# Weights before x in a graph-attention layer's projection, and the first row maxima beside the second half of the mask

## What was changed

In `project` the two weight loads are issued ahead of the three of x. GpSimd makes the low halves of the weights first, each as soon as its high half is there, and clears K2 and sets the ones afterwards. The statistics are split: ten tiles (`FIRST_TILES`) with their variance and reciprocal deviation before the first chunk, the other sixteen within the first two chunks' low halves, their variance at the end of chunk 1 and their deviation at the start of chunk 2. In `attend` TensorE is released to the first row maxima by ScalarE's constants instead of by the last mask piece; it waits for the pieces before the first scores. The turned half of the first mask is loaded ahead of the queries of pairs 1 to 3. `mix` runs the same statistics as before, through the renamed functions.

```diff
@@ -58,6 +58,7 @@
 AT = H * DK // P
 HI, LO = 0, 1
 LOADS = ((0, 5), (5, 10), (10, CHUNKS))
+FIRST_TILES, OTHER_TILES = slice(0, 2 * LOADS[0][1]), slice(2 * LOADS[0][1], TILES)
 X_LOADS = ((0, 3), (3, 8), (8, CHUNKS))
 TURNED = 6
 
@@ -103,47 +104,43 @@
         self.moments, self.std, self.rstd, self.work = small
         self.landings, self.buffers = landings, len(turned_in)
 
-    def moments_of(self, v, loaded):
-        s, work, std, stats = self.s, self.work, self.std, self.stats
-        for (first, end), sem in loaded:
-            v.wait_ge(sem, 16)
-            for c in range(first, end):
-                for u in range(2):
-
-                    v.bn_stats(stats[:, c * 2 + u, :], self.src[:, c * 2 + u, :]).then_inc(s["stats"], 1)
-        v.wait_ge(s["stats"], TILES)
-
-
+    def stats_of(self, v, t):
+        v.bn_stats(self.stats[:, t, :], self.src[:, t, :]).then_inc(self.s["stats"], 1)
+
+    def variance(self, v, n, tiles):
+
+        s, work, stats = self.s, self.work[:, :, tiles], self.stats[:, tiles]
+        v.wait_ge(s["stats"], tiles.stop)
         m0, q0, m1, q1 = (stats[:, :, i] for i in (1, 2, 4, 5))
         v.tensor_tensor(work[:, 1, :], m0, m1, ALU.add).then_inc(s["chain"], 1)
         v.tensor_tensor(work[:, 2, :], m0, m1, ALU.subtract).then_inc(s["chain"], 1)
         v.tensor_tensor(work[:, 3, :], q0, q1, ALU.add).then_inc(s["chain"], 1)
-        v.wait_ge(s["chain"], 3)
-        v.tensor_scalar(self.moments[:, :], work[:, 1, :], 0.5, None, ALU.mult).then_inc(s["chain"], 1)
+        v.wait_ge(s["chain"], n * 12 + 3)
+        v.tensor_scalar(self.moments[:, tiles], work[:, 1, :], 0.5, None, ALU.mult).then_inc(s["chain"], 1)
         v.tensor_tensor(work[:, 4, :], work[:, 2, :], work[:, 2, :], ALU.mult).then_inc(s["chain"], 1)
         v.tensor_scalar(work[:, 0, :], work[:, 3, :], 1.0 / D, EPS, ALU.mult, ALU.add).then_inc(s["chain"], 1)
-        v.wait_ge(s["chain"], 6)
+        v.wait_ge(s["chain"], n * 12 + 6)
         v.tensor_scalar(work[:, 1, :], work[:, 4, :], 0.25, None, ALU.mult).then_inc(s["chain"], 1)
-        v.wait_ge(s["chain"], 7)
-
+        v.wait_ge(s["chain"], n * 12 + 7)
         v.tensor_tensor(work[:, 0, :], work[:, 0, :], work[:, 1, :], ALU.add).then_inc(s["moments"], 1)
-        v.wait_ge(s["std"], 1)
-        v.reciprocal(work[:, 1, :], std[:, :]).then_inc(s["chain"], 1)
-        v.wait_ge(s["chain"], 8)
-
+
+    def reciprocal_deviation(self, v, n, tiles):
+        s, work = self.s, self.work[:, :, tiles]
+        v.wait_ge(s["std"], n + 1)
+        v.reciprocal(work[:, 1, :], self.std[:, tiles]).then_inc(s["chain"], 1)
+        v.wait_ge(s["chain"], n * 12 + 8)
         v.tensor_tensor(work[:, 2, :], work[:, 0, :], work[:, 1, :], ALU.mult).then_inc(s["chain"], 1)
-        v.wait_ge(s["chain"], 9)
+        v.wait_ge(s["chain"], n * 12 + 9)
         v.tensor_tensor(work[:, 3, :], work[:, 2, :], work[:, 1, :], ALU.mult).then_inc(s["chain"], 1)
-        v.wait_ge(s["chain"], 10)
+        v.wait_ge(s["chain"], n * 12 + 10)
         v.tensor_scalar(work[:, 4, :], work[:, 3, :], -0.5, 1.5, ALU.mult, ALU.add).then_inc(s["chain"], 1)
-        v.wait_ge(s["chain"], 11)
-        v.tensor_tensor(self.rstd[:, :], work[:, 4, :], work[:, 1, :], ALU.mult).then_inc(s["chain"], 1)
-        v.wait_ge(s["chain"], 12)
-        v.sem_inc(s["xl"], 2)
-
-    def deviation(self, a):
-        a.wait_ge(self.s["moments"], 1)
-        a.activation(self.std[:, :], self.work[:, 0, :], ACT.Sqrt).then_inc(self.s["std"], 1)
+        v.wait_ge(s["chain"], n * 12 + 11)
+        v.tensor_tensor(self.rstd[:, tiles], work[:, 4, :], work[:, 1, :], ALU.mult).then_inc(s["chain"], 1)
+        v.wait_ge(s["chain"], n * 12 + 12)
+
+    def deviation(self, a, n, tiles):
+        a.wait_ge(self.s["moments"], n + 1)
+        a.activation(self.std[:, tiles], self.work[:, 0, tiles], ACT.Sqrt).then_inc(self.s["std"], 1)
 
     def centre(self, v, c, i):
         v.wait_ge(self.s["xl"], c + 1)
@@ -242,11 +239,11 @@
 
         @block.sync
         def _(sp):
+            sp.dma_start(wqk32, w_qk).then_inc(w_loaded, 16)
+            sp.dma_start(wv32, w_v).then_inc(w_loaded, 16)
             for (first, end), loaded in zip(LOADS, x_loaded):
                 tiles = slice(2 * first, 2 * end)
                 sp.dma_start(x_all[:, tiles, :], x.rearrange("(t p) d -> p t d", p=P)[:, tiles, :]).then_inc(loaded, 16)
-            sp.dma_start(wqk32, w_qk).then_inc(w_loaded, 16)
-            sp.dma_start(wv32, w_v).then_inc(w_loaded, 16)
             for half in range(2):
                 for done in stored[half]:
                     sp.sem_inc(done, 16)
@@ -285,27 +282,41 @@
 
         @block.gpsimd
         def _(g):
+            g.wait_ge(w_hi, 1)
+            g.tensor_tensor(wqk[:, LO], wqk32, wqk[:, HI], ALU.subtract).then_inc(w_lo, 1)
+            g.wait_ge(w_hi, 2)
+            g.tensor_tensor(wv[:, LO], wv32, wv[:, HI], ALU.subtract).then_inc(w_lo, 1)
             g.memset(K2[:, :, :], 0.0).then_inc(consts, 1)
             g.wait_ge(consts, 1)
             g.memset(K2[DK:DK + 1, :, :], 1.0).then_inc(consts, 1)
             g.wait_ge(consts, 2)
             g.memset(V[:, :, :, DK:DK + 1], 1.0).then_inc(consts, 1)
             g.wait_ge(consts, 3)
-            g.wait_ge(w_hi, 1)
-            g.tensor_tensor(wqk[:, LO], wqk32, wqk[:, HI], ALU.subtract).then_inc(w_lo, 1)
-            g.tensor_tensor(wv[:, LO], wv32, wv[:, HI], ALU.subtract).then_inc(w_lo, 1)
 
         @block.vector
         def _(v):
             v.wait_ge(w_loaded, 32)
 
             v.tensor_scalar(wqk32[:, :, :, 0:DK], wqk32[:, :, :, 0:DK], DK ** -0.5, None, ALU.mult).then_inc(split_in, 1)
-            normal.moments_of(v, list(zip(LOADS, x_loaded)))
+            v.wait_ge(x_loaded[0], 16)
+            for t in range(TILES)[FIRST_TILES]:
+                normal.stats_of(v, t)
+            normal.variance(v, 0, FIRST_TILES)
+            normal.reciprocal_deviation(v, 0, FIRST_TILES)
+            v.sem_inc(norm["xl"], 2)
             v.sem_inc(qk_free, 2)
             v.sem_inc(v_free, 2)
 
             def low_halves(c, i, ahead):
+                if c == 2:
+                    normal.reciprocal_deviation(v, 1, OTHER_TILES)
                 for pair in range(PAIRS):
+                    if c < 2:
+                        v.wait_ge(x_loaded[c + 1], 16)
+                        for t in range(2 * LOADS[c + 1][0], 2 * LOADS[c + 1][1])[pair::PAIRS]:
+                            normal.stats_of(v, t)
+                        if (c, pair) == (1, PAIRS - 1):
+                            normal.variance(v, 1, OTHER_TILES)
                     if pair < len(ahead):
                         ahead[pair]()
                     v.wait_ge(qk_hi, c * PAIRS + pair + 1)
@@ -322,11 +333,13 @@
         @block.scalar
         def _(a):
             a.wait_ge(split_in, 1)
-            a.activation(wqk[:, HI], wqk32, ACT.Copy)
+            a.activation(wqk[:, HI], wqk32, ACT.Copy).then_inc(w_hi, 1)
             a.activation(wv[:, HI], wv32, ACT.Copy).then_inc(w_hi, 1)
-            normal.deviation(a)
+            normal.deviation(a, 0, FIRST_TILES)
 
             def high_halves(c, i, ahead):
+                if c == 2:
+                    normal.deviation(a, 1, OTHER_TILES)
                 for pair in range(PAIRS):
                     if pair == 1:
                         for part in ahead:
@@ -460,13 +473,14 @@
             sp.wait_ge(const_v, 1)
             load_k2(0, 0)
             load_q2(0, 0, 0)
-            for pair in range(1, PAIRS):
-                load_q(0, 0, pair)
             for i in range(H // 2):
 
                 sp.wait_ge(piece_done, 2 * (i + 1))
                 sp.dma_start(spare[:, 2 * i * PIECE:2 * (i + 1) * PIECE].rearrange("p (k n) -> p k n", k=2),
                              adj_t[2 * i:2 * i + 2].rearrange("k p n -> p k n")).then_inc(turned_in[i], 16)
+            sp.wait_ge(q_in, 32)
+            for pair in range(1, PAIRS):
+                load_q(0, 0, pair)
             load_stage(H)
 
             def load_weights(s):
@@ -653,6 +667,7 @@
             a.activation(ident[:, :], prob[:, 0, 0:P], ACT.Copy)
             a.activation(identb[:, :], prob[:, 0, 0:P], ACT.Copy).then_inc(const_a, 1)
             a.wait_ge(const_p, 2)
+            a.sem_inc(row_done, 2)
 
             def mask_piece(n, k, parity, turned):
 
@@ -689,7 +704,6 @@
                     a.activation(masks[0][:, turned, at], spare[:, at], ACT.Identity, bias=lift[:, 0:1],
                                  scale=MASKED).then_inc(piece_done, 2)
             a.wait_ge(piece_done, 2 * H)
-            a.sem_inc(row_done, 2)
             a.sem_inc(probs_done, 2)
             a.sem_inc(out_copied, 2)
             a.wait_ge(const_v, 1)
@@ -774,6 +788,7 @@
             for b in range(2 * MAXBLOCKS):
                 max_block(0, 0, 0, b)
             row_turn(0)
+            pe.wait_ge(piece_done, 2 * H)
             for g in (6, 7, 8):
                 for b in WITH_GROUP[g][1]:
```

(7 more changed lines are left out.)

## What the kernel has to compute

```python
def gnn(x, adjacency_matrix, Wks, Wqs, Wvs, Wo):        # 8 heads, key size 64
    adj = jnp.maximum(adjacency_matrix, jnp.eye(n))
    keys    = jnp.einsum('nj,hjk->hnk', x, Wks)
    queries = jnp.einsum('nj,hjk->hnk', x, Wqs)
    values  = jnp.einsum('nj,hjk->hnk', x, Wvs)
    atts = jnp.einsum('hqk,hmk->hqm', queries, keys) / key_dim ** 0.5
    atts = jax.nn.softmax(atts - 1e+16 * (1.0 - adj)[None], axis=-1)
    return jnp.einsum('hqm,hmk,hko->qo', atts, values, Wo)

x = x + gnn(layernorm(x), adj, Wks, Wqs, Wvs, Wo)
x = x + ffn(layernorm(x))     # 8 experts of 256 -> 512 -> 256 with gelu, top 2 of a gate, weighted
```

## The kernel as it stood

| | before |
|---|---|
| time, median of 3 runs | 2328.52 us (2327.7 to 2329.0) |
| the profiled execution's own time | 2328.55 us |
| its span | 2326.2 us |
| TensorE matmul, busy | 2089.8 us (90%) |
| VectorE, busy | 1898.4 us (82%) |
| ScalarE, busy | 1738.0 us (75%) |
| GpSimd, busy | 866.8 us (37%) |
| DMA | 257.90 MB, mean 111 GB/s |

### One profiled run, no edit

One profiled execution on the slowest core, in us unless ns is written; L12 is line 12 of the kernel. 1 busy time (PEld: TensorE's weight loads), 2 busy tenths in 40 slices (PEclk: granted clock), 3 DMA queues, 4 the chain that ended last, 5 costly groups with the idle time before them and its releaser, 6 DMA issues. The chain is left out here.

```text
span 2326.2 us, 60003 instructions
## 1 busy us (share of the span) xinstructions
PE 2089.8 (90%) x23629; PEld 1712.3 (74%) x23630; DVE 1898.4 (82%) x4418; ACT 1738.0 (75%) x2519; POOL 866.8 (37%) x981
## 2 busy tenths in 40 slices
PE   3959999999999999999999999999999996417993
PEld 2636888888888888888788888888888875316882
DVE  4638999999999999999999999999999973573444
ACT  3447989889898989898898989989898880403551
POOL 3002343434343434344443434443434340006771
PEclk9978999999999999999999999999999997558997
DMA  5772333333333333434343333333333219625666
GB/s 147 181 212 69 98 98 98 95 102 99 97 94 103 91 105 90 108 86 110 86 112 85 106 91 108 88 102 95 103 94 86 47 33 215 166 96 124 150 149 214
DMA packets 269121, 257.90 MB, mean 111 GB/s; under 512 B 162625, under 2 KB 229953, under 8 KB 268097
## 3 DMA queue, kind: packets, MB, share of 16 engines
q1 hardware_dynamic: 253552, 219.35, 36.5%
q0 software_dynamic: 6528, 17.83, 2.6%
q10 hardware_dynamic: 8784, 17.17, 2.0%
HBM read 142.71 MB, written 37.90 MB: 78 GB/s over the span
## 5 line engine op out<-in xcount | busy, mean ns | idle before, releaser
L675 ACT ACTIVATE prob<-scores 128x768 f32<-128x768 f32 (+1 forms) x832 | 727.0, 874 | 39.6 <-PE scores L748 23.9
L746 PE MATMUL scores<-Q,K 128*128 128x256 f16 x2704 | 737.6, 273 | 0.2 <-ACT prob_hl L677 0.2
L747 PE MATMUL scores<-Q,K 128*128 128x256 f16 x2704 | 737.6, 273 | 0.0
L677 ACT ACTIVATE prob_hl<-scores 128x768 f16<-128x768 f32 (+1 forms) x832 | 730.6, 878 | 0.0
L527 POOL TENSOR_TENSOR prob_hl<-prob,prob_hl 128x768 f16<-128x768 f32 x208 | 344.1, 1654 | 1031.9 <-ACT prob_hl L677 1031.9
L589 DVE TENSOR_TENSOR prob_hl<-prob,prob_hl 128x768 f16<-128x768 f32 (+1 forms) x624 | 673.3, 1079 | 58.3 <-ACT prob_hl L677 56.6
L762 PE MATMUL outp<-V,prob_hl 128*128 128x129 f16 x5408 | 585.4, 221 | 2.9 <-DVE prob_hl L589 2.1
L764 PE MATMUL outp<-V,prob_hl 128*128 128x65 f16 x5408 | 563.7, 193 | 0.0
L576 DVE CUSTOM_DVE_ANT_0 ring<-ring,mask 128x512 f32<-128x512 f32 (+1 forms) x784 | 497.9, 670 | 51.7 <-PE ring L725 42.6
L725 PE MATMUL ring<-K,Q 128*128 128x512 f16 (+1 forms) x1456 | 482.7, 370 | 37.8 <-ACTq L692 24.4
L762 PEld LDWEIGHTS outp<-V,prob_hl 128*128 128x128 f16 x5408 | 490.2, 97 | 25.9 <-DVE prob_hl L589 3.4
(11 more groups left out here) (170 smaller groups left out, 2031.2 us busy)
## 6 DMA issues: line engine op xcount, KB each, us to landing
K<-K SPq DMA_DIRECT2D x104, 416.0 KB, 4.0
stage<-in_adj SPq DMA_DIRECT2D x97, 416.0 KB, 3.2
stage<-in_adj_t SPq DMA_DIRECT2D x97, 416.0 KB, 4.2
w<-in_w_all SPq DMA_DIRECT2D x105, 79.0 KB, 2.8
w_dram<-w SPq DMA_DIRECT2D x104, 79.0 KB, 2.5
w<-w_dram ACTq DMA_DIRECT2D x4, 2048.0 KB, 14.0
q_dram<-qk SPq DMA_DIRECT2D x52, 128.0 KB, 2.5
K<-qk SPq DMA_DIRECT2D x52, 128.0 KB, 2.5
```

Of the source, the lines that this page charges most:

```text
L675: a.activation(prob[:, g % 2, 0:cols], scores[:, g % 2, 0:cols], ACT.Exp)
L677: a.activation(prob_hl[:, g % 2, HI, 0:cols], scores[:, g % 2, 0:cols], ACT.Exp).then_inc(probs_done, 1)
L746: pe.matmul(o, K[:, h, t * P:(t + 1) * P], Q[:, parity, h, :], start=True, stop=False)
L747: pe.matmul(o, K2[:, u, t * P:(t + 1) * P], Q2[:, u, :], start=False, stop=False)
```

## Forecast, written ahead of the run

Two fixed stretches before attention's steady loop, where no engine is ahead, shift everything behind them: 7 us at the projection's start plus 14 us at attention's start, 21 us together, giving 2307.5 us, 8 times in 10 between 2302 and 2314.

## Timing with the edit

The edit hardly moved the run time (-0.46%).

| | before | after |
|---|---|---|
| time, median of 6 runs each | 2328.68 us | 2317.66 us (2317.05 to 2319.55) |
| ratio to before | | 0.9954, 95% interval 0.9944 to 0.9964 |
| span of the profiled execution | 2326.2 us | 2315.3 us |
| VectorE, busy | 1898.4 us | 1912.8 us |
| last work of the projection on VectorE (start) | 147.04 us | 148.89 us |

The kernel is 11.0 us faster (2328.68 - 2317.66); 21 us were forecast. The copy of the row maxima comes 10.86 us earlier, so that nearly all of the gain is made before attention's steady loop, as forecast. But the split is another one: the projection ends 1.85 us later than before, and attention's start gives 12.7 us.

What follows compares the result with a forecast made beforehand.

Steps and rivals of the forecast that it cites:

- the start of attention: Before attention's steady loop: score blocks start at about 156 us, the row of maxima is copied near 167 instead of 182.44; net 14 us.
- the new start of the projection: Start of the projection: TensorE starts at about 23 us, 12 us earlier, with 5 us given back by later statistics; net 7 us.
- The slower end that the forecast named: Long attention: granted clock about 1% lower, costing some 22 us and ending at 2330 us; slower given 0.02.
- the 9.0 us: Start of the projection: the stretch from VectorE's statistics to TensorE's start, expected to stay 9.0 us after ten tiles.
- 12, -5 and 14: Forecast gains: TensorE 12 us earlier in the projection, 5 us given back by the other statistics, 14 us at attention's start.
- the arrival of the data: Start of the projection: weights and ten tiles of x, 2.9 of 4.9 MB, landed at about 10.5 us by proportion.
- the statistics inside the chunks: Projection's first three chunks: the other 16 statistics (5.3 us) and a second small chain, partly hidden, give back 5 us.
- The term that missed: Start of attention: the last mask piece ends near 166.5 us and does not hold up the copy by much.

## Looking back

### Why the prediction was wrong

The forecast was 21 us, 2307.5 us, with 2302 to 2314 as the range; 2317.66 us was measured. The direction was right, the size nearly twice too large. The 11.0 us gained come from the start of attention, 12.7 us shorter; the new start of the projection, meant to give 7 us, gave nothing, as VectorE's chain of small operations stood still beside GpSimd's clears of K2. The slower end that the forecast named, a lower granted clock over the long attention, did not come: it was 0.957 after and 0.953 before.

**What failed: after the first statistics, TensorE follows as quickly as before.** The forecast carried over the 9.0 us that had lain between the last statistics and the first matmul, and put the first matmul at about 23 us. After the change it took 20.3 us (14.06 to 34.34), and TensorE started at 34.34, against 34.97 before. The cause is GpSimd's clears of K2. The forecast saw that the change puts them behind the low halves of the weights, but counted only the good of it, that the low halves are ready earlier. Behind them, at 15.7 to 27.1 us, the clears run exactly beside VectorE's variance chain, where before they had run at 0.7 to 12.1 us with VectorE idle. Two operations of the chain that read one operand from SBUF, ten columns each, last 5.37 and 5.62 us instead of about 0.17, each to the end of a clear of 5.64 us. From the first of the two to the end of the second it takes 11.1 us (16.03 to 27.13) instead of 0.6, which is 10.5 of the 11.3 us by which the stretch is longer than forecast (20.3 instead of 9.0). Another 1.0 us is the chain's first addition, which waits for GpSimd's low half of the weights of the values, 1.72 us instead of 0.70; the other operations are a little shorter on ten columns than on 26.

That the clears stop the chain is shown by runs. With the clears put first and written as 32-bit elements (2.9 us each) the same chain took 3.1 us instead of 13.2, the first matmul came at 24.39 and the kernel took 2307.99 us. The kernel before took 2327.01 us beside it, so the gain is 19.0 us where the changed kernel has 11.0; the copy of attention's first row maxima came 7.6 us earlier than in the changed kernel. The 9.7 us between the two medians are in part the difference between the two measurements of the kernel before, 2328.68 and 2327.01 us. That 2307.99 lies within 0.5 us of the forecast is in part luck: 1.67 us of it is the difference between those two measurements, and up to the copy, this kernel gained 10.6 us before the first matmul, lost 4.1 in the projection's chunks and gained 12.0 at the start of attention, where 12, -5 and 14 were forecast. With the short clears left in the chain the two waits shrank to 2.60 and 2.84 us and the kernel took 2311.31 us, a gain of 15.7. With the old order of GpSimd alone, f16 clears first, the wait moved to VectorE's scaling of the weights (5.42 us instead of 0.69) and the kernel took 2311.40 us, a gain of 15.6. The Trainium skill, in "SBUF — State Buffer", section "Who interferes with whom", states the rule: GpSimd and VectorE share one pair of ports into SBUF, a VectorE operation in a mode with two ports, which `tensor_scalar` can enter, needs it, and whichever comes second is blocked for the whole instruction. An estimate by that rule is that the clears cost the chain up to 11.3 us (2 x 5.64, their length in the trace of the kernel before); the trace agrees, with 5.37 and 5.62. It would have been the right rival to the forecast. That the ports are the reason is the page's statement; the runs show only that VectorE's operation ends when GpSimd's does.

**What was roughly right: the arrival of the data.** The weights and ten tiles were expected at about 10.5 us by proportion of bytes; the statistics began at 10.70. The proportion itself, 2.9 of 4.9 MB of 16.75 us, gives 9.9, so the hit owes something to rounding up.

**What was mis-sized, to the good: the statistics inside the chunks.** Sixteen tiles' statistics, moved into the first chunks, were to give 5 us back. From the first matmul to the last work of the projection it took 112.1 and 113.2 us in two profiles of the old projection, and 114.6, 116.2, 115.2, 115.3 and 115.6 us in five of the new one: 2.7 us more in the mean, and single profiles differ by more than one. The loss lies where the statistics run: the second and third chunk together took 16.7 us in both profiles of the old projection and 18.5 in all five of the new, 1.8 us more, while the last ten chunks took 85.1 and 85.3 us in the old and 84.6 to 86.2 in the new. Together with a start only 0.63 us earlier, the projection half gave nothing: the kernel before with attention's half alone took 2315.98 us, 11.0 less than the kernel before beside it (ratio 0.9952, 0.9936 to 0.9969), and the whole change gained 11.0 us too (2317.66 us, 0.9954, 0.9944 to 0.9964).

**What was nearly right: the start of attention.** The forecast let the first row maxima run beside the second half of the mask and put 14 us for it (a copy near 167 instead of 182.44 would be 15.4); 35.4 us from the projection's end to the copy of the first row maxima became 22.7, which is 12.7 us. The maxima themselves ran beside the mask pieces as expected, and were turned at 168.2 to 168.6 us. The term that missed is the last mask piece: forecast to end near 166.5 us, or near 168.4 with the projection ending 1.85 us later, it ended at 171.33 and held the copy for 3 us. Its loads were issued 3.9 us earlier after the projection's end, as forecast, but it ended only 1.1 us earlier (22.4 us behind the projection's last work instead of 23.5). Part of it is that the Q loads, now issued behind the pieces, share the DMA rate with the last one: in one execution with them held back it followed its predecessor after 2.09 us, where 3.0 to 3.4 us are measured in five kernels without the hold. The rest, 3.4 to 4.3 us between the first two pieces where the kernel before has 2.1, is not explained by these runs.

The account: 0.63 us from the earlier first matmul, -2.5 us in the chunks, 12.7 us at the start of attention, together 10.86 us at the copy and 11.0 us in the time. Without the clears in the chain the start would have brought 10.6 us (34.97 - 24.39), as the kernel with short clears put first shows.

### What to carry to other kernels

When a change moves work of GpSimd, ask what VectorE does at the new time: work without a deadline, such as clearing a buffer that is first needed in the next stage, can stop a critical chain although nothing waits for it by a semaphore. In the profile such a wait is no idle time but a long instruction: VectorE's busy time in the first 35 us rose from 15.34 to 22.44 us while it did less there, so compare the length of one operation with that of its like, and look which engine's instruction ends at the same moment. Issue loads in the order in which the first product needs them, but put clears where both engines are idle.

### What the runs showed of the hardware

- A VectorE operation on SBUF with one tensor operand and a constant waited for a GpSimd clear each time the two met: 5.37 and 5.62 us for ten columns, 2.60 and 2.84 us beside the shorter clears, 5.42 us for 1024 columns that take 0.69 alone, and 1.18 us for the same 1024 columns beside the write of V's ones. The ten-column operations ended within 0.04 us of the clear and the 1024-column ones 0.55 us behind the end of GpSimd's instruction: the wait lasts as long as that instruction does, and most of the own work comes after it. What was queued behind such an operation on VectorE waited as well (5.29 and 5.22 us).
- It seems to go both ways: with the clears first, GpSimd's write of the ones of V, begun at 12.13 us, took 1.46 us instead of 1.02 while VectorE's scaling of the weights, which had been waiting, ran until 12.62. This is one case, read from the two records, and was not tried by itself.
- Not every operation waits. Ten statistics ran beside GpSimd's subtraction in 3.36 us, 0.34 each, and a two-operand subtraction at 15.75 us took 0.16 beside a clear that had just begun, and a reciprocal at 27.58 us took 0.22 beside the write of V's ones, as it does without it. But two-operand additions did wait for GpSimd's subtraction, which reads SBUF: 2.88 and 2.10 us in the kernel with the old GpSimd order, each ending within 0.04 us of the subtraction. Before the change this was there too, but small: 0.70 us for the first addition behind the statistics. The same section of the Trainium skill's "SBUF — State Buffer" says that two-operand instructions contend with a GpSimd instruction that reads SBUF and not with one that only writes it; these numbers agree.
- GpSimd's clears of K2 cost by the elements in one partition, not by bytes or partitions: 5.64 us for 6656 f16 elements in 128 partitions and in one, 2.86 us for the same bytes as 3328 f32 elements. The rate does not hold for the ones of V, 208 f16 elements in each partition that lie apart, which took 1.02 us.
